# Graph attention with edge-major sums and logits on VectorE, and path weights as products of 64 rows

## The chip, the cores and the metric

The kernel runs on one core of a Trainium2 chip. The core has TensorE (PE, matrix products into PSUM), VectorE (DVE), ScalarE (ACT), GpSimd (POOL), a queue that only issues transfers (SyncE, SP), and 16 DMA engines. The metric is the device time of one execution, in microseconds (us). The kernel before takes 4437.96 us (median of 3 runs, 4437.93 to 4441.91).

## The reference

Two graph layers on 6250 nodes with 128 features and 206250 edges, sorted by their target `dst`. After each comes `x = layernorm(x + layer(x))`.

The first is attention with 8 heads of 16 features, followed by a small feed-forward network:

```python
xl = x @ W_l + b_l;  xr = x @ W_r + b_r;  ee = edge_attr_128 @ W_e
m = leaky_relu(xl[src] + xr[dst] + ee, 0.2)            # one row of 128 per edge
logits = einsum('eho,ho->eh', m, att)                  # 8 numbers per edge
exl = exp(logits - segment_max(logits, dst)[dst])
alpha = exl / segment_sum(exl, dst)[dst]
out = segment_sum(xl[src] * alpha, dst) + b_att
```

The second is a convolution. Each edge runs a small network on its 8 radial numbers, and the result is turned into four path weights of 32 features, which scale the gathered features of the source node before they are summed by target:

```python
h = gelu(gelu(radial @ W_mlp1 / sqrt(8)) @ W_mlp2 / sqrt(64))      # 64 per edge
w00, w01, w10, w11 = h @ Wp_00, h @ Wp_01, h @ Wp_10, h @ Wp_11
mid0 = [w00 * e0 * ea0, w11 * sum(e1 * ea1)];  mid1 = [w01 * e0 * ea1, w10 * e1 * ea0]
n0, n1 = segment_sum(mid0, dst), segment_sum(mid1, dst)
```

## The kernel before

The program is a chain of stages, each a block in which every engine runs a stream of its own, tied to the others by semaphores. `set_up` (0 to about 103 us) projects the nodes, stores the table `xl` and the table `xr_parts` (each value of xr split in three bf16 parts) to HBM, and makes small constants. `attention` (to about 2127 us) and `convolution` (about 2339 to 4371 us) are the two long loops over the edges. `update_nodes` and `finish_nodes` handle the nodes between and behind them.

Both loops take the edges in 403 groups of 512 (4 tiles of 128). In both, GpSimd fetches the source rows of a group with four indirect transfers (L160 in the first loop, L207 in the second), each for 128 rows. In the attention loop the rows land in a ring of 24 groups, and the gather of a group waits until the messages of the group 24 before it are made. Eight groups are gathered during the set-up.

An attention step `k` works on several groups at once. What each engine does in a step, in its order:

- TensorE: the logits of group k-3 (L602: `leaky` times `att_pad`, 8 rows of a PSUM tile that holds 12 groups), then the sums `pre_ps` of group k-1. They are feature-major, with 128 features on the partitions and 512 edges beside each other: `W_e` against the edge attributes (L613), the xr rows spread over the edges by a one-hot matrix `onehotT` (L617), and the gathered rows turned by four transposes into the same sum (L625). Then the message sums of an older group (L634), and for every twelfth group some small products for the running maximum.
- ScalarE: `fifth` = 0.2 times the sums plus 0.2 times the bias (L668), then the one-hot matrix for the messages (L672 four times, L675).
- VectorE: `onehotT` for group k (L698), adding an older group's message sums into the accumulator (L716, twice), at every twelfth group the running maximum (four scans, L737 to L763, and small pieces), the message of an older group (L774, L775), and last `leaky` of group k-1: the larger of the sums plus bias and `fifth` (L781).

Every stream is a loop whose body holds 24 steps, so an engine jumps back once in 24 steps. `wins` is 1 in this data (the narrow case), which picks L617 and one pair of L716 a step.

A convolution step makes the hidden layers on TensorE and ScalarE, the path weights `w_ps` (L1167: for each of two column halves one product with `Wp`, whose 128 rows hold two copies of the 64-row weights on the diagonal with zeros beside them), scales half of them on ScalarE (L1191), multiplies with the gathered rows on VectorE (L1243 to L1254), and sums by target on TensorE (L1160).

## Time and profile before

| | |
|---|---|
| median of 3 runs | 4437.96 us |
| the profiled execution | 4434.29 us |
| its span, first to last instruction | 4432.5 us |
| PE busy | 3346.5 us (75%) |
| DVE busy | 3107.0 us (70%) |
| ACT busy | 1756.0 us (40%) |
| POOL busy | 3211.1 us (72%) |
| mean granted TensorE clock | 0.963 |

The shares are means over stages. On the page, the line of 40 slices shows PE at 7 and DVE at 5 tenths through the first loop, and PE at 8 and DVE at 8 through the second, with POOL at 7 in both. POOL's busy time counts the 0.95 us of each indirect transfer's issue and not the 0.30 us between two of them, so its 72% is to be read with the gaps beside it. "Issue" as the reason of an idle time means that the engine waited for nothing that the profile shows. An operation on VectorE that follows another without a wait starts about 0.08 us before the other's end is recorded, so durations of neighbours overlap a little.

### The profile page before, as it was taken

Reading aid. Unit: us, or ns where it says so; the run is one execution under the profiler, and the core shown is the slowest. Engines: PE = TensorE matmul, PEld = TensorE weight load, DVE = VectorE, ACT = ScalarE, POOL = GpSimd, SP = SyncE. Lnnn points to the kernel's source line nnn. Section 1 sums busy time; section 2 is a strip of 40 time slices with the busy share of each in tenths; the row PEclk is TensorE's granted clock in tenths of the full one; section 3 lists DMA queues with packets and bytes.
Section 4 is the critical chain, followed back from the end, with each engine's and each line's share of the span. In section 5 each row is a group of like instructions: output and inputs, shape, how many; then the busy total and the mean of one; then the engine's idle time right before and its main releaser. Section 6 shows DMA issues by size and latency. Waiting matters only on the chain. (4 is left out here: it accounts for less than half of the span.)

```text
span 4432.5 us, 85281 instructions
## 1 busy us (share of the span) xinstructions
PE 3346.5 (75%) x14932; PEld 2255.2 (51%) x14932; DVE 3107.0 (70%) x9402; ACT 1756.0 (40%) x5040; POOL 3211.1 (72%) x3340
## 2 busy tenths in 40 slices
PE   2877777777777777777677777777778778788776
PEld 2444444444444444444555555555556555555555
DVE  4555555555555556556887888888888888888887
ACT  1455555555555555556432222222222222222222
POOL 3777777777777777775557777777777777777774
PEclk6999999999999999999898999999999999999999
DMA  6655555555555555553111222222222222222221
GB/s 190 182 142 141 141 143 143 142 141 142 142 142 142 144 142 139 144 142 102 60 36 50 56 56 56 56 56 56 56 56 56 56 56 56 55 56 56 56 56 51
DMA packets 395329, 430.88 MB, mean 97 GB/s; under 512 B 195075, under 2 KB 286855, under 8 KB 394904
## 3 DMA queue, kind: packets, MB, share of 16 engines
q0 software_dynamic: 103168, 211.49, 18.1%
q1 hardware_dynamic: 291576, 216.71, 18.0%
q14 instruction: 272, 2.23, 0.2%
q8 instruction: 25, 0.41, 0.0%
q10 hardware_dynamic: 288, 0.04, 0.0%
HBM read 411.11 MB, written 16.78 MB: 97 GB/s over the span
## 5 line engine op out<-in xcount | busy, mean ns | idle before, releaser
L160 POOL DMA_INDIRECT ring_rows<-xl,ring_idx x1612 | 1525.6, 946 | 552.1 <-issue 514.6
L207 POOL DMA_INDIRECT ahead_rows<-feat,ahead_idx x1612 | 1547.8, 960 | 505.4 <-issue 502.4
L1160 PE MATMUL conv_sums_ps<-conv_vals,conv_onehot 128*128 128x256 f32 x3224 | 827.7, 401 | 415.8 <-DVE conv_vals L1254 415.8
L1191 ACT ACTIVATE conv_scaled<-conv_w_ps,c_xT 128x64 f32<-128x64 f32 x1612 | 373.4, 314 | 1421.3 <-PE conv_w_ps L1167 1408.1
L1160 PEld LDWEIGHTS conv_sums_ps<-conv_vals,conv_onehot 128*128 128x128 f32 x3224 | 594.5, 194 | 641.6 <-issue 565.7
L781 DVE SCALAR_TENSOR_TENSOR attn_leaky<-attn_pre_ps,c_b_r,attn_fifth 128x512 f32<-128x512 f32 x403 | 302.0, 749 | 673.0 <-ACT attn_fifth L668 657.5
L668 ACT ACTIVATE attn_fifth<-attn_pre_ps,c_b_r 128x512 f32<-128x512 f32 x403 | 276.8, 687 | 916.2 <-PE attn_pre_ps L625 900.5
L625 PE MATMUL attn_pre_ps<-c_ident,ring_rows 128*128 128x128 f32 x1612 | 266.5, 289 | 473.3 <-DMA ring_rows<-xl,ring_idx 472.3
L625 PEld LDWEIGHTS attn_pre_ps<-c_ident,ring_rows 128*128 128x128 f32 x1612 | 176.4, 142 | 743.8 <-DMA ring_rows<-xl,ring_idx 724.3
L672 ACT ACTIVATE attn_far<-c_iota,c_dst_pos 128x128 f32<-128x128 f32 x1612 | 510.2, 389 | 0.6
L1243 DVE TENSOR_TENSOR conv_dots<-ahead_rows,c_xT 128x384 f32<-128x384 f32 x403 | 225.0, 558 | 355.2 <-DMA ahead_rows<-feat,ahead_idx 355.2
L634 PE MATMUL attn_sums_ps<-attn_msg,attn_onehot 128*128 128x136 f32 x3224 | 464.1, 290 | 11.7 <-DVE c_acc_attn L716 9.0
L613 PE MATMUL attn_pre_ps<-c_xT,c_W_e 128*128 128x512 f32 x806 | 423.5, 607 | 46.0 <-DMA attn_xr_win<-xr_parts 46.0
L602 PE MATMUL attn_logit_ps<-attn_leaky,attn_att_pad 128*96 128x512 f32 (+2 forms) x806 | 433.8, 621 | 0.0
L634 PEld LDWEIGHTS attn_sums_ps<-attn_msg,attn_onehot 128*128 128x128 f32 x3224 | 423.6, 200 | 15.2 <-issue 9.8
L1167 PE MATMUL conv_w_ps<-c_Wp,conv_hid 128*128 128x256 f32 x1612 | 423.9, 386 | 0.0
L1216 DVE TENSOR_SCALAR conv_onehot<-c_iota,c_dst_pos 128x128 f32<-128x128 f32 x1612 | 369.1, 325 | 1.4 <-DVE c_acc_conv L1206 0.8
L1167 PEld LDWEIGHTS conv_w_ps<-c_Wp,conv_hid 128*128 128x128 f32 x1612 | 315.3, 196 | 46.0 <-ACT conv_hid L1197 1.3
L675 ACT ACTIVATE attn_onehot<-attn_far,c_one 128x512 f32<-128x512 f32 x403 | 290.8, 722 | 22.1 <-ACT attn_far L672 4.8
L1177 PE MATMUL conv_hid_ps<-ahead_radial,c_mlp 16*128 16x256 f32 x806 | 281.6, 429 | 22.0 <-PEq L788 22.0
L613 PEld LDWEIGHTS attn_pre_ps<-c_xT,c_W_e 128*128 128x128 f32 x806 | 153.1, 195 | 246.8 <-issue 198.8
L775 DVE TENSOR_TENSOR attn_msg<-ring_rows,attn_turn_ps 128x512 f32<-128x512 f32 x403 | 272.0, 675 | 0.0
(168 smaller groups left out, 4377.3 us busy)
## 6 DMA issues: line engine op xcount, KB each, us to landing
c_xT<-in_attrT SPq DMA_DIRECT2D x403, 256.0 KB
attn_rel<-rel_group SPq DMA_DIRECT2D x403, 126.0 KB
ring_rows<-xl,ring_idx POOLq DMA_INDIRECT x1612
ahead_rows<-feat,ahead_idx POOLq DMA_INDIRECT x1612
ahead_radial<-in_radialT SPq DMA_DIRECT2D x806, 8.0 KB
attn_xr_win<-xr_parts SPq DMA_DIRECT2D x403, 31.5 KB
attn_limit<-limit SPq DMA_DIRECT2D x403, 16.0 KB
ahead_idx<-in_src_tiles SPq DMA_DIRECT2D x403, 2.0 KB
```

Source lines behind the costliest of these rows:

```text
L160: pool.indirect_dma_start(self.rows[:, b, t, :], None, self.q["xl"][:, :], bass.IndirectOffsetOnAxis(ap=self.idx[:, s.slot(2), j * TG + t: ...
L207: pool.indirect_dma_start(self.rows[:, k.slot(U), t, :], None, self.q["feat"][:, :], bass.IndirectOffsetOnAxis(ap=self.idx[b][:, t:t + 1], ...
L602: nc.tensor.matmul(logit_ps[0:n * H, s.slot(2), :], att_pad[:, lo:lo + n * H], leaky[:, g.slot(2), :], start=j == 0, stop=j == n - 1).then ...
L613: nc.tensor.matmul(pre_ps[:, g.slot(2), :], sb["W_e"][:, :], attrT[:, b, :], start=True, stop=False)
L625: last = nc.tensor.matmul(pre_ps[:, g.slot(2), t * P:(t + 1) * P], xl_rows[:, g.slot(NX), t, :], ident[:, :], is_transpose=True, start=Fal ...
L634: last = nc.tensor.matmul(to, onehot[:, g.slot(2), t, :], msg[:, g.slot(2), t, :, :].rearrange("p h o -> p (h o)"), start=wins > 1 or t == ...
L672: nc.scalar.activation(far[:, t, :], sb["iota"][:, :], ACT.Abs, bias=sb["dst_pos"][:, bass.ds(g.index(TG, t), 1)], scale=-1.0).then_inc(fa ...
L781: nc.vector.scalar_tensor_tensor(out=leaky[:, z.slot(2), :], in0=pre_ps[:, z.slot(2), :], scalar=sb["b_r"][:, 0:1], in1=fifth[:, z.slot(2) ...
L1160: last = nc.tensor.matmul(to, onehot[:, g.slot(2), t, :], vals[:, g.slot(2), t, :], start=wins > 1 or t == 0, stop=wins > 1 or t == TG - 1)
L1167: last = nc.tensor.matmul(w_ps[:, g.slot(2), c:TG:2, :], hid2[:, g.slot(2), c * P:(c + 1) * P], sb["Wp"][:, :, :], start=True, stop=True)
L1191: nc.scalar.activation(scaled[:, g.slot(2), t, :], w_ps[:, g.slot(2), t, 0:2 * MUL], ACT.Copy, scale=edge4[:, bass.ds(g.index(TG, t), 1), ...
L1216: last = nc.vector.tensor_scalar(onehot[:, g.slot(2), t, :], sb["iota"][:, :], sb["dst_pos"][:, bass.ds(g.index(TG, t), 1)], None, ALU.is_ ...
```

## The change

Attention's sums become edge-major: 128 edges of a tile on the partitions and 128 features beside each other. The W_e product and the xr product swap their operands and are issued in four pieces of 128 columns each. The gathered rows are already edge-major, so the four transposes go, and VectorE adds them to the sums. The bias of xr is added in the set-up, before xr is split. `leaky` is formed in place in PSUM by VectorE, from `fifth` as before, and is then multiplied with `att` and summed over each head's 16 features on VectorE. The 8 logits of each edge go to an SBUF tile `logits` for 12 groups, and TensorE transposes that tile once per 12 groups, where it multiplied with `att_pad` at every group. In the second loop the path weights are made by four products of 64 rows with 128 columns, the lower 64 rows of `hid2` and of `Wp` in one, the upper 64 in the other, on two PSUM banks, where there were two products of 128 rows with 256 columns. The readers of `w_ps` take the new layout.

```diff
-                  (att_col[:, :], q["L0_gnn_att"].rearrange("h o -> (h o)").rearrange("(p a) -> p a", a=1)),
+                  (sb["att"][:, :], q["L0_gnn_att"].rearrange("h o -> (h o)").rearrange("(a n) -> a n", a=1).partition_broadcast(P).rearrange("p a n -> p (a n)")),
                   (sb["window_row"][:, :], q["window_row"]),
-                  (sb["b_r"][:, 0:1], q["b_r_column"]),
                   (sb["W_e"][:, :], q["L0_gnn_W_e"])]
...
+                sp.dma_start(sb["b_r"][:, :], in_each("L0_gnn_b_r")).then_inc(weights_loaded, 16)
...
+                def bias(n):
+                    dve.wait_ge(xr_projected, n + 1)
+                    here = proj[:, n % 8, :].rearrange("p (t f) -> p t f", f=D)
+                    nc.vector.tensor_tensor(here, here, bc(sb["b_r"][:, :], 1, NB), ALU.add).then_inc(biased_ready, 1)
+
+                bias(0)
                 for n in range(BATCHES + 1):
+                    if n + 1 < BATCHES:
+                        bias(n + 1)
...
-        leaky = tile("leaky", [P, 2, GE])
-        att_pad = tile("att_pad", [P, 2 * ROWS - H])
+        logits = tile("logits", [P, 2, TG, ROWS])
...
-                    if live(3):
-                        g = k.back(3)
-                        s, j, n = place(g)
-                        pe.wait_ge(leaky_ready, g.uses())
-                        if j == 0:
-                            at_least(pe, max_steps, s.back(1).index(MS))
-                        lo = (B - 1 - j) * H
-                        nc.tensor.matmul(logit_ps[0:n * H, s.slot(2), :], att_pad[:, lo:lo + n * H], leaky[:, g.slot(2), :], start=j == 0, stop=j == n - 1).then_inc(logit_ready, 1)
+                    if closing(k, 3, live):
+                        s, n, g = closing(k, 3, live)
+                        pe.wait_ge(summed_ready, g.uses())
+                        at_least(pe, max_steps, s.back(1).index(MS))
+                        for t in range(TG):
+                            last = nc.tensor.transpose(logit_ps[0:n * H, s.slot(2), t * P:(t + 1) * P], logits[:, s.slot(2), t, 0:n * H], ident[:, :])
+                        last.then_inc(logit_ready, 1)
...
-                        at_least(pe, leaky_ready, g.back(2).uses())
-                        nc.tensor.matmul(pre_ps[:, g.slot(2), :], sb["W_e"][:, :], attrT[:, b, :], start=True, stop=False)
+                        at_least(pe, summed_ready, g.back(2).uses())
+                        for t in range(TG):
+                            nc.tensor.matmul(pre_ps[:, g.slot(2), t * P:(t + 1) * P], attrT[:, b, t * P:(t + 1) * P], sb["W_e"][:, :], start=t == 0, stop=False)
                         pe.wait_ge(onehotT_ready, g.uses())
-                        if wins == 1:
-                            rows = NARROW * PARTS
-                            nc.tensor.matmul(pre_ps[:, g.slot(2), :], xr_win[0:rows, b, 0, 0, :], onehotT[0:rows, g.slot(2), :], start=False, stop=False)
-                        else:
-                            for t in range(TG):
-                                cols = slice(t * P, (t + 1) * P)
+                        for t in range(TG):
+                            cols = slice(t * P, (t + 1) * P)
+                            if wins == 1:
+                                rows = NARROW * PARTS
+                                last = nc.tensor.matmul(pre_ps[:, g.slot(2), cols], onehotT[0:rows, g.slot(2), cols], xr_win[0:rows, b, 0, 0, :], start=False, stop=t == TG - 1)
+                            else:
                                 for c in range(PARTS):
-                                    nc.tensor.matmul(pre_ps[:, g.slot(2), cols], xr_win[:, b, t, c, :], onehotT[:, g.slot(2), cols], start=False, stop=False)
-                        pe.wait_ge(rows_gathered[g.slot(NX)], g.uses(NX, 16 * TG))
-                        for t in range(TG):
-                            last = nc.tensor.matmul(pre_ps[:, g.slot(2), t * P:(t + 1) * P], xl_rows[:, g.slot(NX), t, :], ident[:, :],
-                                                    is_transpose=True, start=False, stop=t == TG - 1)
+                                    last = nc.tensor.matmul(pre_ps[:, g.slot(2), cols], onehotT[:, g.slot(2), cols], xr_win[:, b, t, c, :], start=False, stop=t == TG - 1 and c == PARTS - 1)
                         last.then_inc(pre_ready, 1)
...
-                    act.wait_ge(pre_ready, g.uses())
+                    act.wait_ge(added_ready, g.uses())
                     at_least(act, leaky_ready, g.back(2).uses())
-                    nc.scalar.activation(fifth[:, g.slot(2), :], pre_ps[:, g.slot(2), :], ACT.Identity, scale=0.2, bias=sb["b_r"][:, 1:2]).then_inc(fifth_ready, 1)
+                    nc.scalar.activation(fifth[:, g.slot(2), :], pre_ps[:, g.slot(2), :], ACT.Copy, scale=0.2).then_inc(fifth_ready, 1)
...
+                    if live(2):
+                        y = k.back(2)
+                        here = pre_ps[:, y.slot(2), :]
+                        dve.wait_ge(fifth_ready, y.uses())
+                        nc.vector.tensor_tensor(here, here, fifth[:, y.slot(2), :], ALU.max).then_inc(leaky_ready, 1)
...
+                    if live(2):
+                        y = k.back(2)
+                        here = pre_ps[:, y.slot(2), :].rearrange("p (t f) -> p t f", f=D)
+                        dve.wait_ge(leaky_ready, y.uses())
+                        nc.vector.tensor_tensor(here, here, bc(sb["att"][:, :], 1, TG), ALU.mult).then_inc(weighed_ready, 1)
...
+                    if live(2):
+                        y = k.back(2)
+                        s, j, _ = place(y)
+                        if j == 0:
+                            at_least(dve, logit_ready, s.back(2).uses())
+                        dve.wait_ge(weighed_ready, y.uses())
+                        nc.vector.reduce_sum(logits[:, s.slot(2), :, j * H:(j + 1) * H], pre_ps[:, y.slot(2), :].rearrange("p (t h o) -> p t h o", t=TG, o=O),
+                                             mybir.AxisListType.X).then_inc(summed_ready, 1)
                     if live(1):
                         z = k.back(1)
-                        dve.wait_ge(fifth_ready, z.uses())
-                        at_least(dve, logit_ready, z.back(2).uses())
-                        nc.vector.scalar_tensor_tensor(out=leaky[:, z.slot(2), :], in0=pre_ps[:, z.slot(2), :], scalar=sb["b_r"][:, 0:1], in1=fifth[:, z.slot(2), :], op0=ALU.add, op1=ALU.max).then_inc(leaky_ready, 1)
+                        here = pre_ps[:, z.slot(2), :]
+                        dve.wait_ge(pre_ready, z.uses())
+                        dve.wait_ge(rows_gathered[z.slot(NX)], z.uses(NX, 16 * TG))
+                        nc.vector.tensor_tensor(here, here, xl_rows[:, z.slot(NX), :, :].rearrange("p t f -> p (t f)"), ALU.add).then_inc(added_ready, 1)
...
-        w_ps = bank("w_ps", [P, 2, TG, D])
+        w_ps = bank("w_ps", [P, 2, 2, GE])
...
-                            last = nc.tensor.matmul(w_ps[:, g.slot(2), c:TG:2, :], hid2[:, g.slot(2), c * P:(c + 1) * P], sb["Wp"][:, :, :], start=True, stop=True)
-                        last.then_inc(w_ready, 1)
+                            for half in range(2):
+                                rows = slice(half * HID, (half + 1) * HID)
+                                nc.tensor.matmul(w_ps[:, g.slot(2), half, c * D:(c + 1) * D], hid2[rows, g.slot(2), c * P:(c + 1) * P],
+                                                 sb["Wp"][rows, half, :], start=True, stop=True).then_inc(w_ready, 1)
...
-                        nc.scalar.activation(scaled[:, g.slot(2), t, :], w_ps[:, g.slot(2), t, 0:2 * MUL], ACT.Copy,
+                        nc.scalar.activation(scaled[:, g.slot(2), t, :], w_ps[:, g.slot(2), t // 2, t % 2 * D:t % 2 * D + 2 * MUL], ACT.Copy,
...
-                        to, w = vals[:, s, :, :], w_ps[:, s, :, :]
+                        to, w = vals[:, s, :, :], w_ps[:, s, :, 0:2 * D].rearrange("p a (c f) -> p a c f", f=D)
+
+                        def paired(ap):
+                            return ap.rearrange("p (a c) f -> p a c f", a=2)
```

VectorE in one step of the attention loop (a step without work on the maximum), the kernel before:

```order
L698 TENSOR_SCALAR attn_onehotT<-attn_rel,c_window_row 126x512
L703 ISA
L703 TENSOR_LOAD c_tile_block
L703 ISA x2
L82 REGISTER_ALU
L716 ISA
L716 SCALAR_TENSOR_TENSOR c_acc_attn<-attn_sums_ps,c_keep,c_acc_attn 128x136
L716 ISA
L716 SCALAR_TENSOR_TENSOR c_acc_attn<-attn_sums_ps,c_pass_on,c_acc_attn 128x136
```

and, in the same step's second half, the piece that is followed by the next step's first row:

```order
L774 COPY attn_msg<-attn_turn_ps 128x32
L775 TENSOR_TENSOR attn_msg<-ring_rows,attn_turn_ps 128x32x16
L779 REGISTER_ALU
L781 SCALAR_TENSOR_TENSOR attn_leaky<-attn_pre_ps,c_b_r,attn_fifth 128x512
L698 TENSOR_SCALAR attn_onehotT<-attn_rel,c_window_row 126x512
```

The same engine in the changed kernel, from the messages of one step to those of the next:

```order
L776 COPY attn_msg<-attn_turn_ps 128x32
L777 TENSOR_TENSOR attn_msg<-ring_rows,attn_turn_ps 128x32x16
L785 TENSOR_REDUCE attn_logits<-attn_pre_ps 128x4x8
L790 REGISTER_ALU
L792 TENSOR_TENSOR attn_pre_ps<-attn_pre_ps,ring_rows 128x512
L690 TENSOR_SCALAR attn_onehotT<-attn_rel,c_window_row 126x512
L695 TENSOR_TENSOR attn_pre_ps<-attn_pre_ps,attn_fifth 128x512
L700 ISA
L700 TENSOR_LOAD c_tile_block
...
L713 SCALAR_TENSOR_TENSOR c_acc_attn<-attn_sums_ps,c_pass_on,c_acc_attn 128x136
L720 TENSOR_TENSOR attn_pre_ps<-attn_pre_ps,c_att 128x512
```

One operation of 512 elements for `leaky` has gone, and four have come: the addition of the gathered rows (L792), the maximum (L695), the product with `att` (L720) and the sum over each head (L785). L792 is the last of a step and L695 the second of the next, with only `onehotT` between them.

TensorE at the sums of three groups in the kernel before:

```order
L602 MATMUL attn_logit_ps<-attn_leaky,attn_att_pad 56x512
L613 MATMUL attn_pre_ps<-c_xT,c_W_e 128x512
L617 MATMUL attn_pre_ps<-attn_onehotT,attn_xr_win 128x512
L625 MATMUL attn_pre_ps<-c_ident,ring_rows 128x128
L625 MATMUL attn_pre_ps<-c_ident,ring_rows 128x128 x3
```

and in the changed kernel:

```order
L612 MATMUL attn_pre_ps<-c_W_e,c_xT 128x128
L612 MATMUL attn_pre_ps<-c_W_e,c_xT 128x128 x3
L618 MATMUL attn_pre_ps<-attn_xr_win,attn_onehotT 128x128
L618 MATMUL attn_pre_ps<-attn_xr_win,attn_onehotT 128x128 x3
L599 MATMUL attn_logit_ps<-c_ident,attn_logits 56x128
L599 MATMUL attn_logit_ps<-c_ident,attn_logits 56x128 x3
```

The transposes of the gathered rows are gone and so is TensorE's wait for them; the logit product of each group has become a set of four transposes per 12 groups (of 7 in the first, as here).

## Rows read from the trace of the kernel before

**Rows 1.** Three stretches: width, busy us of each engine, PEclk, DMA share, GB/s
```profile
1000.00:1500.00 500.00, 376.75 (x1788) 224.30 (x1787) 291.06 (x717) 262.96 (x618) 378.05 (x401) 0.97 0.52 142
2080.00:2127.00 47.00, 30.45 (x164) 24.73 (x163) 36.39 (x97) 32.68 (x82) 0.00 (x0) 0.78 0.01 3
3000.00:4000.00 1000.00, 791.89 (x3175) 581.75 (x3174) 819.52 (x2784) 293.33 (x1194) 757.99 (x795) 0.98 0.23 56
```

**Rows 2.** The page's costliest groups: the two gathers
```profile
L160 POOL DMA_INDIRECT ring_rows<-xl,ring_idx x1612 | 1525.6, 946 | 552.1 <-issue 514.6
L207 POOL DMA_INDIRECT ahead_rows<-feat,ahead_idx x1612 | 1547.8, 960 | 505.4 <-issue 502.4
```

**Rows 3.** Groups by line in 1000 to 1500 us (columns as on the page)
```profile
L672 ACT ACTIVATE attn_far<-c_iota,c_dst_pos 128x128 f32<-128x128 f32 x402 | 127.2, 390 | 0.0
L634 PE MATMUL attn_sums_ps<-attn_msg,attn_onehot 128*128 128x136 f32 x800 | 115.6, 290 | 0.0
...
L613 PE MATMUL attn_pre_ps<-c_xT,c_W_e 128*128 128x512 f32 x200 | 104.5, 604 | 0.0
L781 DVE SCALAR_TENSOR_TENSOR attn_leaky<-attn_pre_ps,c_b_r,attn_fifth 128x512 f32<-128x512 f32 x101 | 75.7, 750 | 173.5 <-ACT attn_fifth L668 168.6 <-issue 4.8
L675 ACT ACTIVATE attn_onehot<-attn_far,c_one 128x512 f32<-128x512 f32 x100 | 72.2, 722 | 4.7 <-ACT attn_far L672 1.6
L668 ACT ACTIVATE attn_fifth<-attn_pre_ps,c_b_r 128x512 f32<-128x512 f32 x100 | 68.7, 687 | 222.1 <-PE attn_pre_ps L625 217.9 <-issue 4.2
L775 DVE TENSOR_TENSOR attn_msg<-ring_rows,attn_turn_ps 128x512 f32<-128x512 f32 x100 | 67.5, 675 | 0.0
L625 PE MATMUL attn_pre_ps<-c_ident,ring_rows 128*128 128x128 f32 x400 | 66.5, 289 | 123.3 <-DMA ring_rows<-xl,ring_idx 123.1
...
L617 PE MATMUL attn_pre_ps<-attn_onehotT,attn_xr_win 126*128 126x512 bf16 x100 | 38.1, 381 | 0.0
L698 DVE TENSOR_SCALAR attn_onehotT<-attn_rel,c_window_row 126x512 bf16<-126x512 bf16 x101 | 35.9, 355 | 17.1 <-issue 17.1
...
L725 DVE TENSOR_TENSOR attn_top<-attn_logit_ps,attn_top 96x512 f32<-96x512 f32 x8 | 5.5, 686 | 0.3
```

**Rows 4.** Timeline: start us, us, engine, line; back-to-back work and a hand-over
```profile
1209.26 0.74 DVE L781 SCALAR_TENSOR_TENSOR attn_leaky<-attn_pre_ps,c_b_r,attn_fifth 128x512 f32<-128x512 f32 x1
1209.92 0.34 DVE L698 TENSOR_SCALAR attn_onehotT<-attn_rel,c_window_row 126x512 bf16<-126x512 bf16 x1
...
1210.94 0.69 DVE L725 TENSOR_TENSOR attn_top<-attn_logit_ps,attn_top 96x512 f32<-96x512 f32 x1
...
1211.66 0.63 ACT L663 ACTIVATE attn_top<-attn_top 96x512 f32<-96x512 f32 x1 [1.38 <-DVE attn_top L725]
```

**Rows 5.** Timeline where VectorE's loop turns round
```profile
1058.45 0.75 DVE L781 SCALAR_TENSOR_TENSOR attn_leaky<-attn_pre_ps,c_b_r,attn_fifth 128x512 f32<-128x512 f32 x1 [3.74 <-ACT attn_fifth L668]
...
1063.46 0.35 DVE L698 TENSOR_SCALAR attn_onehotT<-attn_rel,c_window_row 126x512 bf16<-126x512 bf16 x1 [4.25 <-issue]
```

**Rows 6.** VectorE's groups by line in 0 to 160 us, the set-up
```profile
L428 DVE TENSOR_TENSOR set_proj<-set_proj,set_parts 128x512 f32<-128x512 f32 x13 | 9.1, 697 | 29.9 <-ACT set_parts L416 29.9
...
L452 DVE TENSOR_REDUCE set_widest<-set_span 1x1 f32<-1x403 f32 x1 | 0.6, 553 | 0.0
```

**Rows 7.** Timeline at the attention loop's start and end
```profile
107.61 0.52 DVE L698 TENSOR_SCALAR attn_onehotT<-attn_rel,c_window_row 126x512 bf16<-126x512 bf16 x1 [4.08 <-DMA attn_rel<-rel_group]
...
110.12 2.08 PE L613 MATMUL attn_pre_ps<-c_xT,c_W_e 128*128 128x512 f32 x2 [46.00 <-DMA attn_xr_win<-xr_parts]
...
2097.59 4.18 PE L634 MATMUL attn_sums_ps<-attn_msg,attn_onehot 128*128 128x136 f32 x16 [0.51 <-DVE attn_msg L775]
...
2126.82 0.35 DVE L716 SCALAR_TENSOR_TENSOR c_acc_attn<-attn_sums_ps,c_pass_on,c_acc_attn 128x136 f32 x1
```

**Rows 8.** Groups by line in 3000 to 3500 us, the convolution loop
```profile
L1167 PE MATMUL conv_w_ps<-c_Wp,conv_hid 128*128 128x256 f32 x397 | 104.4, 386 | 0.0
...
L1243 DVE TENSOR_TENSOR conv_dots<-ahead_rows,c_xT 128x384 f32<-128x384 f32 x100 | 55.8, 558 | 89.3 <-DMA ahead_rows<-feat,ahead_idx 89.3
```

More of the change, by code:

```diff
@@ L327, in _ @@
             def _(pe):
-                pe.wait_ge(weights_loaded, 48)
+                pe.wait_ge(weights_loaded, 64)
                 for n in range(BATCHES):
@@ L364, in _ @@
                 dve.memset(acc[:, :, :, :], 0.0)
-                dve.wait_ge(masks, 7)
+                dve.wait_ge(masks, 4)
                 dve.tensor_copy(sb["iota"][:, :], iota_i[:, :])
                 dve.tensor_copy(sb["row"][:, :], p_i[:, :])
-                dve.wait_ge(weights_loaded, 48)
+                dve.wait_ge(weights_loaded, 64)
                 for n in range(BATCHES):
@@ L413, in _ @@
                     if n < BATCHES:
-                        act.wait_ge(xr_projected, n + 1)
+                        act.wait_ge(biased_ready, n + 1)
                         at_least(act, parts_stored[n % SLOTS], n // SLOTS * 16)
@@ L1195, in body @@
                     act.wait_ge(hid2_ready, g.uses())
-                    at_least(act, w_ready, g.back(2).uses())
+                    at_least(act, w_ready, g.back(2).uses(1, 4))
                     nc.scalar.activation(hid2[:, g.slot(2), :], hid2_ps[:, 0:HE], ACT.Gelu_apprx_tanh, scale=1.0 / float(np.sqrt(HID))).then_inc(gelu2_ready, 1)
@@ L1244, in body @@
                         dve.wait_ge(scaled_ready, g.uses(1, TG))
-                        nc.vector.tensor_tensor(scal[:, :, :], w[:, :, 2 * MUL:3 * MUL], e0, ALU.mult).then_inc(products, 1)
+                        nc.vector.tensor_tensor(paired(scal[:, :, :]), w[:, :, :, 2 * MUL:3 * MUL], paired(e0), ALU.mult).then_inc(products, 1)
                         dve.wait_ge(products, g.index(PRODUCTS, 1))
@@ L1452 @@
     arrays = {k: np.ascontiguousarray(v) for k, v in a.items()
-              if k.startswith("L0") and k[len("L0_gnn_"):] not in NODE_ROWS + ("b1", "b_r")}
+              if k.startswith("L0") and k[len("L0_gnn_"):] not in NODE_ROWS + ("b1",)}
     arrays |= {
```

31 lines of the change are left out of this document (10 added, 21 removed).

## The prediction

> **What bounds the kernel now.** I read the table of stretches first. The two edge loops fill the time, from about 107 to 2127 us and from 2339 to 4371 us. In 1000 to 1500 us no engine is busy for more than 76% of the time, and in 3000 to 4000 us DVE reaches 82% [rows 1], so the bound is a pace that the busy shares don't show. The page's groups name it: 1612 indirect transfers in each loop, 0.946 and 0.960 us each, with 514.6 and 502.4 us of "issue" idle between them [rows 2], which is 0.3 us for each. In 1000 to 1500 us GpSimd ran 401 of them [rows 1], one per 1.247 us, so a group of four takes 4.99 us. In 3000 to 4000 us it ran 795, or 5.03 us a group. Everybody else waits for the rows: TensorE's transposes idle 123.1 of 500 us for the gather [rows 3], ScalarE's `fifth` 217.9 us for the transposes, and VectorE's `leaky` 168.6 us for `fifth` [rows 3]. In the second loop VectorE idles 89.3 of 500 us for gathered rows [rows 8]. The gather is issued ahead by GpSimd alone and this change doesn't touch it. So each loop has a floor of 5.0 us a step, and an edit gains nothing there unless the floor moves. It can lose, as soon as one engine needs more than 4.99 us a step.
>
> **Attention, VectorE.** 500 us hold 100.2 steps, so its 291.06 us busy [rows 1] are 2.90 us a step. An operation that follows without a wait starts before the last one's end: `leaky` starts at 1209.26, lasts 0.74, and `onehotT` starts at 1209.92 [rows 4], so each costs its duration less 0.08. Out goes `leaky`, 0.75 [rows 3], for 0.67. In come four operations on 128x512. The trace has no maximum, product or addition in place in PSUM by these operands, but near rows. The set-up's subtraction in place in PSUM takes 0.697 [rows 6], the subtraction from PSUM in this loop 0.686 and the message product 0.675 [rows 3]. `leaky` itself, with three operands, took 0.750. I take 0.69, with 0.675 and 0.75 as ends. For the sum over 16 features no row of this size exists: a reduction of 403 elements took 0.553 [rows 6], against which 109 more at the rate of the scale 403:512 give 0.70 at most. I take 0.69 again. By the Trainium skill ("VectorE: DVE Perf Modes", rules for kernel authors) a `tensor_reduce` on a hot path runs at 1x and is to be restructured away; by that page's cycle counts, 512 elements, 8 of fill and about 150 of start at 0.96 GHz, it would be 0.70 us, an estimate, which would add 4 us to the sum. So the four cost 4 x (0.69 - 0.08) = 2.44, and the step is 2.90 - 0.67 + 2.44 = 4.67 us. That alone would still hide behind 4.99.
>
> **The wait that comes with it.** In the changed order the addition of the gathered rows (L792) is the last operation of a step, and the maximum (L695) is the second of the next, with only `onehotT` between. The maximum needs `fifth` of the same group, which ScalarE can only start once the addition has ended. A hand-over from VectorE to ScalarE took 0.03 (1210.94 + 0.69 to 1211.66 [rows 4]), `fifth` takes 0.69 [rows 3], and I put the way back at 0.04. So the maximum starts 0.76 after the addition's end. `onehotT`, 0.355 [rows 3], fills 0.27 of that, and no operation can start early over the gap, so the step grows by 0.49 + 0.08 = 0.57 us, to 5.24. Queued behind the waiting maximum are the accumulations, the product, the messages and the sum, and for these wait TensorE (messages and the next sums) and GpSimd (a ring slot is free once its message is made). In the kernel before, this exchange lay under the gather's wait.
>
> **The loop's turn.** Once in 24 steps VectorE stands still for 4.25 us with no releaser (1059.20 to 1063.46 [rows 5]; in this window four such waits make 17.1 us [rows 3]). Today the ring makes up for it; a VectorE that is the bound pays it. It covers one 0.57, so (4.25 - 0.57) / 24 = 0.15 us a step. That makes 5.39 us, 0.40 above the gather's pace.
>
> **The other engines.** TensorE loses the transposes and the logit product. The W_e product was 2 passes of 512 columns, 1.05 us a step; it becomes 8 passes of 128, and 8 of 136 columns take 115.6/100 = 1.16 [rows 3], so about 1.1. The xr product of 0.38 [rows 3] becomes four, between 0.38 and 4 x 0.38 = 1.5; I take 0.5, as the columns are the same in number. With the message sums, 1.16, and small ones TensorE has about 3.0 us of work in 5.39, against 3.76 before [rows 1]. Its sums have the 4.6 us from one group's reduction to a later addition, so it hides. ScalarE keeps its work, and one wait grows: the first message of each 12 groups needs a factor that ScalarE makes behind `fifth`, four L672 and L675: 0.69 + 4 x 0.39 less overlap + 0.72 [rows 3], 2.8 to 3.0 us after the addition, while VectorE arrives after some 2.5. That is 0.4 us x 34 = 14 us.
>
> **Set-up and second loop.** The 13 additions of the bias, 13 x 0.61 = 8 us, lie in a stage where VectorE idles 29.9 us before L428 [rows 6] while stores drain, and two slow column loads become broadcasts: 0, with 5 us either way. The path weights took 104.4/100 = 1.04 us a step [rows 8]. Four products of 64 rows are 8 passes of 128 columns: 0.5 us if the two halves of the array work side by side, 1.2 if they queue. Either way TensorE, 792 of 1000 us busy [rows 1], has 1.0 us a step to spare, and the gather sets the pace: 0. ScalarE and VectorE read as many elements as before. No row shows a product on part of the array. The Trainium skill ("TensorEngine Tiling (Array Packing)", Key Properties) says that changing the tiling mode drains TensorE, here twice a step; by that rule the products would cost more than their passes, and the sum would stay the same within the 1.0 us to spare.
>
> **The sum.** The loop's first product starts at 110.1 [rows 7]. 403 steps x 5.39 = 2172, the factor waits 14, and of the tail's 47 us VectorE is idle for 47 - 36.39 = 10.6 [rows 1], which stays since the gathers are over by then. The loop ends at 110 + 2172 + 14 + 11 = 2307 instead of 2127.2 [rows 7]: +180 us. The span is 4432.5 + 180 = 4612.5, the profiled execution has 1.8 us around its span, and the median of the runs is 3.7 above the profiled one: 4618 us, 4.1% slower.
>
> **The rivals.** (1) *The gather stays the bound, no slower than before.* If VectorE's step is at most 4.99 the loop keeps its pace: 4438 us. For it: the bare work is 4.67. It decides at 0.40 us a step less than I have, which needs most of the wait for `fifth` gone, as no price of the four operations within 0.06 does it. Against it: the wait stands in VectorE's own stream, where a fuller ring can't help. (2) *TensorE's clock.* At 1.2 GHz its 3.0 us become 6.0, more than VectorE's step, which then adds up to 0.6 x 403 = 240 us; over half of the loop, 120: about 4738 us. Against it: its idle stretches would be of 1 to 2 us, and a TensorE that falls behind is busy again. The Trainium skill ("TensorE: Matmul & The Clock Gate", Part 1) has the clock follow recent activity; the row on the tail agrees with it. (3) *VectorE bounds, but cheaper:* the turn of the loop is absorbed and the operations take 0.675: 5.24 - 0.06 = 5.18, 85 us less, 4533 us. (4) *The second loop gains:* only if something other than the gather bounded it; with 5.03 us set by GpSimd I see at most 10 us from its tail, on top of (1): 4428 us.
>
> **How the numbers follow.** My forecast has 0.70, (1) 0.09, (2) 0.09, (3) 0.09, (4) 0.03. A measurement of this kernel tells about 0.2% (9 us) from no change. (2), (3) and the forecast are slower by more: 0.88. (1) is within 0.2% in most of its cases: 0.08. Faster: 0.04. The forecast's own ends: 0.675 for the four operations takes off 24 us, 0.75 adds 97; the loop's turn unpaid takes off 60. So the range is 4533 to 4720, which takes in (3) and part of (2).
>
> **What would show it.** In the attention loop's middle: VectorE over 85% busy with steps of 5.3 to 5.5 us; L695 waiting about 0.5 us for ScalarE's L668 in nearly every step; L690 idle about 4.2 us in one step of 24; the four new groups at 0.67 to 0.75 each; GpSimd waiting for `attn_msg` beyond its 0.3; TensorE no longer waiting for `ring_rows`. The second loop at 5.0 us a step with L207 the pace. Wrong, if L792 waits for gathered rows in most steps (then (1)), or if it waits for TensorE's L618 with a low granted clock (then (2)).

## The result, and the profile after

The changed kernel took 4686.62 us, the kernel before 4440.79 us on the same chip: a ratio of 1.0555 [1.0544, 1.0567], or 5.5% slower. The forecast was 4618 us, so the direction and most of the size came as worked out, and the time lies inside the range of 4533 to 4720, but 68 us more were lost than the sum held. The first three lines are from the page of the profiled execution after: the span, then PE's granted clock in 40 slices, then the attention loop's gather.

```profile
span 4685.9 us, 92721 instructions
PEclk6677766777667666666689899999999999999998
L160 POOL DMA_INDIRECT ring_rows<-xl,ring_idx x1612 | 1522.4, 944 | 751.5 <-issue 474.7
```

The gather took 0.944 us each time instead of 0.946 [rows 2], but the idle time before it rose from 552.1 [rows 2] to 751.5 us, and only 474.7 of that is its own issue time, where it had been 514.6 of 552.1. Nearly all of the loss lies in the attention loop: its last accumulation ends at 2375.3 us instead of 2127.2, and from there to the last values of the second loop the changed kernel loses only 2.5 us more (4367.5 to 4618.0 us). These are the stretches that answer to [rows 1] (columns: length, then busy time and count of PE, PEld, DVE, ACT and POOL, the granted clock, DMA share and GB/s), the third for the whole loop:

```profile
1000.00:1500.00 500.00, 351.31 (x1914) 314.10 (x1914) 420.07 (x916) 228.84 (x558) 339.83 (x361) 0.69 0.47 128
3000.00:4000.00 1000.00, 829.82 (x3981) 545.06 (x3980) 822.11 (x2786) 296.56 (x1194) 757.58 (x796) 0.94 0.23 56
107.00:2375.00 2268.00, 1579.23 (x8585) 1407.48 (x8585) 1893.37 (x4117) 1025.88 (x2488) 1489.68 (x1578) 0.68 0.46 125
```

In the first stretch POOL ran 361 transfers, so a step of four took 5.54 us instead of 4.99. VectorE rose from 291 to 420 us busy. In the second stretch POOL ran 796, where it had run 795. The groups of the first stretch (busy us, mean ns of one | idle just before them):

```profile
L695 DVE TENSOR_TENSOR attn_pre_ps<-attn_pre_ps,attn_fifth 128x512 f32<-128x512 f32 x90 | 63.0, 700 | 35.5 <-ACT attn_fifth L663 35.5
L720 DVE TENSOR_TENSOR attn_pre_ps<-attn_pre_ps,c_att 128x512 f32<-128x512 f32 x90 | 62.1, 690 | 0.0
L792 DVE TENSOR_TENSOR attn_pre_ps<-attn_pre_ps,ring_rows 128x512 f32<-128x512 f32 x90 | 61.9, 688 | 0.0
L785 DVE TENSOR_REDUCE attn_logits<-attn_pre_ps 128x32 f32<-128x512 f32 x90 | 61.4, 682 | 0.0
L663 ACT ACTIVATE attn_fifth<-attn_pre_ps 128x512 f32<-128x512 f32 x91 | 54.3, 597 | 259.7 <-DVE attn_pre_ps L792 259.7
```

The addition L792 never waited for gathered rows here: VectorE no longer waits for the gather. Who waits for whom is in the tables of VectorE's and GpSimd's waits over the whole loop (total us, times, longest):

```profile
DVE attn_pre_ps L695 <- ACT attn_fifth L663: 158.9, 386, 0.7
DVE c_acc_attn L713 <- issue: 114.3, 319, 0.7
DVE attn_onehotT L690 <- PE attn_pre_ps L618: 22.8, 9, 2.7
DVE attn_msg L776 <- PE attn_sums_ps L629: 20.1, 18, 2.7
DVE attn_onehotT L690 <- issue: 16.5, 5, 3.5
DVE c_acc_attn L704 <- issue: 7.2, 30, 0.2
POOL ring_rows L160 <- DVE attn_msg L777: 246.2, 164, 3.1
```

The first line is the wait that the forecast named. The second it did not have. It stands ahead of the accumulation, whose address is a number that VectorE first loads from a table (`block_of`, a `value_load`). In the order of time:

```profile
1207.57 0.68 DVE L792 TENSOR_TENSOR attn_pre_ps<-attn_pre_ps,ring_rows 128x512 f32<-128x512 f32 x1
1207.83 0.94 POOL L160 DMA_INDIRECT ring_rows<-xl,ring_idx  x1 [3.05 <-DVE attn_msg L777]
1208.16 0.34 DVE L690 TENSOR_SCALAR attn_onehotT<-attn_rel,c_window_row 126x512 bf16<-126x512 bf16 x1
1208.28 0.60 ACT L663 ACTIVATE attn_fifth<-attn_pre_ps 128x512 f32<-128x512 f32 x1 [5.23 <-DVE attn_pre_ps L792]
1208.91 0.70 DVE L695 TENSOR_TENSOR attn_pre_ps<-attn_pre_ps,attn_fifth 128x512 f32<-128x512 f32 x1 [0.41 <-ACT attn_fifth L663]
1209.96 0.36 DVE L713 SCALAR_TENSOR_TENSOR c_acc_attn<-attn_sums_ps,c_keep,c_acc_attn 128x136 f32 x1 [0.35 <-issue]
```

`fifth` starts 0.03 us after the addition's end, the maximum 0.03 us after the end of `fifth`, and the accumulation 0.35 us after the maximum's end, with nothing to wait for. GpSimd had waited 3.05 us for the ring slot that the message product L777 frees, and 246.2 us in the whole loop: the gather now waits for VectorE, where VectorE had waited for the gather. The loop's 2268 us are 1893 us of VectorE's work, 159 for `fifth`, 121.5 (114.3 + 7.2) ahead of the accumulations, 39 (22.8 + 16.5) at the turns of the loop, 20 for message sums, and 35 in small waits and at the loop's ends.

### The profile page after: what moved, and what is told of

The parts are those of the page before. It is cut to its first block and busy times, and to the rows that moved or that the text cites. A ratio compares the mean times of both kernels' runs of the same rounds, so it can differ in the third digit from the quotient of the medians.

```text
span 4685.9 us, 92721 instructions
## 1 busy us (share of the span) xinstructions
PE 3472.9 (74%) x17893; PEld 2677.3 (57%) x17893; DVE 3825.7 (82%) x10620; ACT 1728.0 (37%) x5040; POOL 3209.8 (68%) x3337
## 5 line engine op out<-in xcount | busy, mean ns | idle before, releaser
L160 POOL DMA_INDIRECT ring_rows<-xl,ring_idx x1612 | 1522.4, 944 | 751.5 <-issue 474.7
L612 PE MATMUL attn_pre_ps<-c_W_e,c_xT 128*128 128x128 f32 x3224 | 697.6, 386 | 271.2 <-DVE attn_logits L785 224.9
L612 PEld LDWEIGHTS attn_pre_ps<-c_W_e,c_xT 128*128 128x128 f32 x3224 | 621.9, 287 | 317.1 <-issue 227.9
L663 ACT ACTIVATE attn_fifth<-attn_pre_ps 128x512 f32<-128x512 f32 x403 | 240.7, 597 | 1199.7 <-DVE attn_pre_ps L792 1199.7
L695 DVE TENSOR_TENSOR attn_pre_ps<-attn_pre_ps,attn_fifth 128x512 f32<-128x512 f32 x403 | 281.9, 700 | 159.5 <-ACT attn_fifth L663 158.9
L1180 PEld LDWEIGHTS conv_w_ps<-c_Wp,conv_hid 64*128 64x128 f32 x3224 | 225.5, 198 | 153.7 <-issue 152.4
L1180 PE MATMUL conv_w_ps<-c_Wp,conv_hid 64*128 64x128 f32 x3224 | 304.7, 310 | 0.0
L1186 PE MATMUL conv_hid_ps<-conv_hid,c_mlp 128*128 128x256 f32 x806 | 285.3, 436 | 1.8 <-ACT conv_hid L1214 1.8
L720 DVE TENSOR_TENSOR attn_pre_ps<-attn_pre_ps,c_att 128x512 f32<-128x512 f32 x403 | 278.4, 691 | 0.8
L792 DVE TENSOR_TENSOR attn_pre_ps<-attn_pre_ps,ring_rows 128x512 f32<-128x512 f32 x403 | 277.2, 688 | 0.2 <-PE attn_pre_ps L618 0.2
L785 DVE TENSOR_REDUCE attn_logits<-attn_pre_ps 128x32 f32<-128x512 f32 x403 | 274.8, 682 | 0.4
## 6 DMA issues: line engine op xcount, KB each, us to landing
attn_xr_win<-xr_parts SPq DMA_DIRECT2D x403, 31.5 KB
```

What stands on the lines that cost most here:

```text
L160: pool.indirect_dma_start(self.rows[:, b, t, :], None, self.q["xl"][:, :], bass.IndirectOffsetOnAxis(ap=self.idx[:, s.slot(2), j * TG + t: ...
L612: nc.tensor.matmul(pre_ps[:, g.slot(2), t * P:(t + 1) * P], attrT[:, b, t * P:(t + 1) * P], sb["W_e"][:, :], start=t == 0, stop=False)
L1180: nc.tensor.matmul(w_ps[:, g.slot(2), half, c * D:(c + 1) * D], hid2[rows, g.slot(2), c * P:(c + 1) * P], sb["Wp"][rows, half, :], start=T ...
L1186: nc.tensor.matmul(hid2_ps[:, 0:HE], sb["mlp2"][:, :], hid1[:, g.slot(2), :], start=True, stop=True).then_inc(hid2_ready, 1)
```

## The experiments

| kernel | us | ratio to the kernel before |
|---|---|---|
| changed kernel | 4686.62 | 1.0555 [1.0544, 1.0567] |
| table load ahead of the maximum | 4541.07 | 1.0229 [1.0212, 1.0246] |
| addition ahead of the head sum | 4472.20 | 1.0078 [1.0062, 1.0095] |
| both | 4469.97 | 1.0074 [1.0057, 1.0091] |
| without the product with `att` | 4468.77 | 1.0064 [1.0047, 1.008] |
| half the gather, changed kernel | 4686.41 | 1.0558 [1.054, 1.0575] |
| half the gather, kernel before | 3948.62 | 0.8895 [0.888, 0.8909] |
| half the gather, both edits | 4360.91 | 0.9825 [0.9807, 0.9842] |
| W_e products twice | 4688.71 | 1.0559 [1.0541, 1.0577] |
| second loop's change alone | 4439.57 | 1.0004 [0.9995, 1.0014] |

Each was timed beside the kernel before on the same chip. Diffs are against the changed kernel where nothing else is said.

The kernels with half the gather, and the one without the product, leave out part of the work and serve the timing alone.

**The table load ahead of the maximum** (`e1_load_first`). Theory: the load stands behind the waiting maximum in VectorE's own stream, so it only starts when that goes. Rival: the gap belongs to the accumulation.

```diff
+                    loaded = [[dve.value_load(sb["tile_block"][0:1, ...]) for w in range(wins)] for n in messages(...)]
                     if live(2):
                         dve.wait_ge(fifth_ready, y.uses())
                         nc.vector.tensor_tensor(here, here, fifth[...], ALU.max)
-                        block_of = [dve.value_load(sb["tile_block"][0:1, ...]) for w in range(wins)]
```

> In each attention step VectorE reads the block number (the register load ahead of L713) before the maximum instead of behind it. Theory A (VectorE's own stream bounds the loop: 4.73 us busy a step, 0.39 waiting for ScalarE, 0.30 of issue idle ahead of the accumulations, 0.10 at the loop's turn; TensorE's clock costs nothing): the 0.30 goes, at most 403 x 0.30 = 121 us, so about 4570 us. Rival B (TensorE at a granted clock of 0.69 is about as long as VectorE's step, 5.1 us at its lower level): the gap turns into VectorE waiting for TensorE's sums, and less than half of it is gained, over 4625 us. Rival C (the gap is the cost of the first accumulation itself): no change, 4687 us.

Measured: 4541.07 us, 146 us less than the changed kernel. The maximum, now L697, still waits, and the accumulation L714 follows it directly:

```profile
1208.61 0.35 DVE L690 TENSOR_SCALAR attn_onehotT<-attn_rel,c_window_row 126x512 bf16<-126x512 bf16 x1
1209.37 0.70 DVE L697 TENSOR_TENSOR attn_pre_ps<-attn_pre_ps,attn_fifth 128x512 f32<-128x512 f32 x1 [0.41 <-ACT attn_fifth L663]
1209.97 0.35 DVE L714 SCALAR_TENSOR_TENSOR c_acc_attn<-attn_sums_ps,c_keep,c_acc_attn 128x136 f32 x1
```

The accumulation starts 0.60 us after the maximum instead of 1.05 us. That is the gap of 0.35 and the overlap of some 0.08 that a gap prevents: over the 349 gaps, 121.5 + 349 x 0.08 = 149 us, against 146 measured. The forecast of this run had left the overlap out, with at most 121. The trace also records the load itself (DVEq is VectorE's sequencer, which hands it its instructions), first in the changed kernel, then with the load moved (durations in ns, then first and last start in us):

```profile
L700 DVEq TENSOR_LOAD <-c_tile_block x1: 309/309/309, 1209.0 to 1209.0; - x1
L691 DVEq TENSOR_LOAD <-c_tile_block x1: 305/305/305, 1207.1 to 1207.1; - x1
```

In the changed kernel the load starts 0.1 us behind the maximum's start at 1208.91. With the load moved it starts at 1207.1, before `onehotT` does, and is long done when the accumulation is due. The load's place was the cause, and the rival is out.

**The addition ahead of the head sum** (`e2_add_first`). With the sum over 16 features (L785) behind the addition, ScalarE has 0.6 us more to make `fifth` before the maximum is due.

```diff
+                    if live(1):
+                        nc.vector.tensor_tensor(here, here, xl_rows[...], ALU.add).then_inc(added_ready, 1)
                     if live(2):
                         nc.vector.reduce_sum(...)
-                    if live(1):
-                        nc.vector.tensor_tensor(here, here, xl_rows[...], ALU.add).then_inc(added_ready, 1)
```

> VectorE adds the gathered rows of group k-1 before it sums group k-2 over the heads, so that ScalarE's fifth lies beside the 0.61 us of the sum. Theory A: the wait of the maximum (0.39) and the lost overlap (0.08) go, 0.47 x 403 = 190 us, so about 4500 us; the issue gap ahead of the accumulations stays. Rival B: TensorE gets the summed signal 0.6 us later and at its lower clock can't keep a step of 5.1 us, so VectorE waits for pre_ps or the message sums and the time stays over 4590 us.

Measured: 4472.20 us, 214 us less than the changed kernel. The first line is the maximum's group in 1000 to 1500 us, with no idle time ahead; the second is a wait over the whole loop:

```profile
L695 DVE TENSOR_TENSOR attn_pre_ps<-attn_pre_ps,attn_fifth 128x512 f32<-128x512 f32 x102 | 70.0, 686 | 0.0
DVE c_acc_attn L713 <- issue: 80.7, 301, 0.6
```

The whole wait for `fifth` goes, as the forecast's mechanism says. The gap ahead of the accumulation shrinks from 0.36 (114.3/319) to 0.27 us (80.7/301) and stays. The trace says why (the load's row is from the view of its source line):

```profile
1209.54 0.60 ACT L663 ACTIVATE attn_fifth<-attn_pre_ps 128x512 f32<-128x512 f32 x1 [1.71 <-DVE attn_pre_ps L784]
1210.28 0.69 DVE L695 TENSOR_TENSOR attn_pre_ps<-attn_pre_ps,attn_fifth 128x512 f32<-128x512 f32 x1
L700 DVEq TENSOR_LOAD <-c_tile_block x1: 314/314/314, 1210.3 to 1210.3; - x1
1211.22 0.36 DVE L713 SCALAR_TENSOR_TENSOR c_acc_attn<-attn_sums_ps,c_keep,c_acc_attn 128x136 f32 x1 [0.25 <-issue]
```

`fifth` ends at 1210.14, while `onehotT` still runs, so the maximum starts on time. The load stands behind the maximum's wait even so: it starts only after the end of `fifth`, and the accumulation some 0.92 us later, with the maximum alone to cover that time. In the kernel before, the load stood behind the wait of `leaky`, but `leaky` and `onehotT` both ran between that wait and the accumulation, 0.92 us from the start of `leaky` to the accumulation (1209.26 to 1210.18), and in about half of the steps the gap is near 0.1 us. The table of its waits has only 58 longer ones:

```profile
DVE c_acc_attn L716 <- issue: 23.5, 58, 0.7
```

The changed order puts `onehotT` ahead of the maximum, so the load has one operation less as cover. With the 159 us of waits, the 31 us of overlap that they prevented (386 x 0.08) and the 34 us by which the gap shrank, the edit would give 224 us. It gave 214, more than the 190 expected, which had left out the gap. Its step is 5.00 us (400 transfers in the stretch), level with the gather's pace.

**Both edits** (`e3_both`).

> Both edits together. Theory A: VectorE's step would be 4.73 + 0.10 = 4.83 us, under the gather's 4.99, so the gather is the floor again: 4435 to 4470 us, level with the kernel before, with VectorE waiting for gathered rows. Rival B: TensorE's 5.1 us at the lower clock bound the loop and the time stays at 4490 us or more. If neither the gather nor TensorE is a floor (rival D), the step is 4.83 and the time about 4395 us.

Measured: 4469.97 us, no better than the second edit alone. The addition's group in 1000 to 1500 us shows why:

```profile
L785 DVE TENSOR_TENSOR attn_pre_ps<-attn_pre_ps,ring_rows 128x512 f32<-128x512 f32 x100 | 69.2, 692 | 33.1 <-DMA ring_rows<-xl,ring_idx 30.3 <-PE attn_pre_ps L618 2.7
```

It waits for gathered rows again, and the stretch holds 401 transfers, as before. This is the gather's floor. The profiled span is still 31.5 us above that of before: 7 us because the last gather is issued later (2085.9 against 2079.0), 21 us because 69.3 us instead of 48.1 pass from there to the end of the last accumulation, and some 3 us behind it. In that tail VectorE has its longer steps to work off with no gather to hide them: it is busy for 51.1 of the 69.3 us, against 37.4 of 48. No run tested what a shorter tail would give.

**Without the product with `att`** (`e6_no_att`), the logits' weights being left out: VectorE's work gets 0.6 us shorter and every wait stays where it was.

> The changed kernel without the product with att (that part of the logits is left out), so one of the four new VectorE operations is gone. Theory A: the step falls by 0.61 us from 5.55 to 4.94, under the gather's 4.99, so about 403 x 0.56 = 225 us less, 4460 to 4475 us, with VectorE just beginning to wait for gathered rows. Rival B (TensorE at its lower clock is at 5.1 us): 4500 us or more.

Measured: 4468.77 us. One operation of 0.69 us less brings back the floor (400 transfers in the stretch), though the two stalls are still there, 37.9 and 31.7 us in 500:

```profile
DVE attn_pre_ps L695 <- ACT attn_fifth L663: 37.9, 94, 0.5
DVE c_acc_attn L713 <- issue: 31.7, 89, 0.7
```

So the stalls don't cost time by themselves, only on top of the four operations. The changed step is 5.54 - 4.99 = 0.55 us above the floor, and any 0.55 us of VectorE's stream will do, work as well as waiting.

**Half of the gather**: two of four transfers a step, the other rows zero, in the changed kernel (`e7_half_after`), in the kernel before (`e8_half_before`), and in the version with both edits (`e9_half_both`).

```diff
-        for t in range(TG):
+        for t in range(TG // 2):
-                        dve.wait_ge(rows_gathered[...], z.uses(NX, 16 * TG))
+                        dve.wait_ge(rows_gathered[...], z.uses(NX, 8 * TG))
```

> The changed kernel with only two of the four row gathers of each attention group (the other half of the rows are zeros set once in the set-up, some 10 us), so GpSimd's pace falls from 4.99 to 2.5 us a step. Theory A: VectorE bounds, nothing is gained in the loop: 4670 to 4705 us. Rival F (the gather, or its sharing of the ring and of SBUF with VectorE, still sets the pace in part): under 4650 us.

> The kernel before with the same two of four gathers in the attention loop. Theory A: the gather was its floor at 4.99 us a step, so it falls to the next engine, TensorE with 3.76 us of work a step and the exchange TensorE, ScalarE, VectorE, 3.9 to 4.2 us: 320 to 440 us less, 4000 to 4130 us. Rival G (the floor was something else that runs at 5 us): within 20 us of 4450.

> The kernel of the third experiment (register load and addition moved forward) with only two of the four row gathers of each attention group. Theory A: that kernel's 4470 us stood on the gather's pace of 4.99 us a step, while VectorE's own step is its 4.50 us busy plus about 0.2 of waits, 4.7 us; without the gather's floor it falls by some 0.25 to 0.3 x 403 = 100 to 120 us, to 4350 to 4375 us, still far above the 3949 us of the kernel before with the same half gathers. Rival B (TensorE, granted about 0.8, was a second floor near 4.99): over 4430 us.

Measured: 4686.41, 3948.62 and 4360.91 us. The stretch 1000 to 1500 us of the three, in that order:

```profile
1000.00:1500.00 500.00, 355.25 (x1911) 316.71 (x1911) 419.57 (x916) 228.72 (x556) 169.71 (x180) 0.67 0.39 104
```

```profile
1000.00:1500.00 500.00, 471.28 (x2416) 303.83 (x2415) 385.76 (x963) 352.66 (x832) 254.92 (x270) 0.99 0.58 156
```

```profile
1000.00:1500.00 500.00, 335.23 (x2277) 297.33 (x2278) 478.65 (x1089) 271.99 (x661) 201.92 (x215) 0.87 0.47 124
```

The edit also clears the ring in the set-up, which starts the loop 2 to 4 us later. The changed kernel gains nothing from half the transfers: the gather isn't its bound. The kernel before gains 490 us (320 to 440 were expected), which shows that the gather was. Its step falls to 500/135 = 3.70 us, and TensorE is then busy for 471 of 500 us, so it is likely the next bound. With both edits the step is 500/107.5 = 4.65 us, with VectorE busy for 479 of 500. So without the gather's floor the edge-major form costs 412 us more than the feature-major one even in its better order, and the floor hides nearly all of that. No version tried beats the kernel before with the whole gather in it.

**The W_e products twice** (`e5_pe_twice`), the second set replacing the first: if TensorE's fallen clock cost time, more work on it would cost more.

```diff
-                        for t in range(TG):
-                            nc.tensor.matmul(pre_ps[...], attrT[...], sb["W_e"][:, :], start=t == 0, stop=False)
+                        for again in range(2):
+                            for t in range(TG):
+                                nc.tensor.matmul(pre_ps[...], attrT[...], sb["W_e"][:, :], start=t == 0, stop=again == 0 and t == TG - 1)
```

> The changed kernel with the four W_e products of each group issued twice, the second set replacing the first. TensorE's work grows by 1.1 us a step at 2.4 GHz, 2.1 at 1.2 GHz. Theory A (VectorE bounds, TensorE and its clock have slack): within 20 us of the changed kernel's 4687, and the granted clock rises above 0.69 in the attention loop because TensorE is busier. Rival B (the low clock costs time by itself): with a higher clock the message sums and pre_ps come earlier and the time falls below 4660. Rival B2 (TensorE is a co-bound): the time grows by over 60 us.

Measured: 4688.71 us, the same as the changed kernel.

```profile
1000.00:1500.00 500.00, 358.30 (x2640) 326.48 (x2639) 419.32 (x917) 227.86 (x555) 338.71 (x360) 0.91 0.48 128
L613 PE MATMUL attn_pre_ps<-c_W_e,c_xT 128*128 128x128 f32 x1443 | 216.3, 312 | 67.0 <-DVE attn_logits L787 66.8
```

The granted clock rose from 0.69 to 0.91, and TensorE's busy time went only from 351 to 358 us although it ran 2640 products instead of 1914. The W_e products of a step took 2.4 us (216.3/90) instead of 1.7, the other products got shorter, and neither moved the time.

**The second loop's change alone** (`e4_conv_alone`), in the kernel before.

```diff
-                            last = nc.tensor.matmul(w_ps[:, g.slot(2), c:TG:2, :], hid2[:, ...], sb["Wp"][:, :, :], start=True, stop=True)
+                            for half in range(2):
+                                rows = slice(half * HID, (half + 1) * HID)
+                                nc.tensor.matmul(w_ps[:, g.slot(2), half, ...], hid2[rows, ...], sb["Wp"][rows, half, :], start=True, stop=True)
```

> The kernel before with only the second loop's change (four products of 64 rows on two PSUM banks). Theory A: the gather sets the second loop at 5.03 us a step, so the time is that of the kernel before within 5 us, about 4443 us, and the products take less of TensorE. Rival E (changing the array's tiling mode drains TensorE twice a step and the products become late): the loop is 0.1 us a step or more longer, over 4480 us.

Measured: 4439.57 us, no effect. From this run, 3000 to 4000 us:

```profile
3000.00:4000.00 1000.00, 831.66 (x3977) 544.73 (x3975) 820.02 (x2778) 297.63 (x1194) 757.98 (x795) 0.94 0.23 56
L1169 PE MATMUL conv_w_ps<-c_Wp,conv_hid 64*128 64x128 f32 x1592 | 152.3, 313 | 0.0
L1160 PE MATMUL conv_sums_ps<-conv_vals,conv_onehot 128*128 128x256 f32 x1589 | 444.7, 428 | 168.1 <-DVE conv_vals L1260 167.5 <-issue 0.6
L1249 DVE TENSOR_TENSOR conv_dots<-ahead_rows,c_xT 128x384 f32<-128x384 f32 x199 | 111.1, 558 | 178.3 <-DMA ahead_rows<-feat,ahead_idx 178.3
```

The path weights fell from 1.04 to 0.77 us a step (152.3/199). But the granted clock fell too, from 0.98 to 0.94, TensorE's whole busy time rose from 792 to 832 us, and VectorE waits for gathered rows as before. No idle time stands ahead of the four products, so the drain that the rival expected doesn't show there. Whether the slower products around them come from the clock or from the change of shape was not found.

## Why the prediction was right, and where it fell short

*The floor.* Both loops stood on the gather's 4.99 and 5.03 us a step. Right for the first loop: half the transfers take 490 us from the kernel before and none from the changed one. In the second loop VectorE's waits for gathered rows bear it out, but no run took transfers away there.

*VectorE's work.* The four new operations were put at 0.69 us; they took 0.700, 0.690, 0.682 and 0.688. The step's work came to 1893/403 = 4.70 us, where the sum has 4.67 and 0.08 for the overlap that the stall takes: 21 us less than forecast over 403 steps, though it holds some 28 us of overlap lost at the gaps that the sum didn't have. The Trainium skill's warning that `tensor_reduce` runs at 1x ("VectorE: DVE Perf Modes", rules for kernel authors) held in its size: 0.682 us measured, 0.70 by its cycles, an estimate. The sum over each head was no slower than the other three operations.

*The wait for `fifth`.* The place, releaser and cause were right, as the second experiment shows by removing it. The size was too high: 159 us instead of 403 x 0.49 = 197. The term took 0.69 us for `fifth`, from the operation with a bias. The change makes it a copy with a scale alone, which took 0.597 us. The diff shows that the operation changes, and the forecast kept the old row's duration.

*The step that failed: what stands between the maximum and the accumulation.* The sum has no term there. It priced VectorE's operations and took what stands between them as free, as the kernel before had only 23.5 us of such gaps in its loop. The table load was in the code, and `onehotT`'s move ahead of the maximum was in the change. Together they cost 121.5 us of gaps and some 28 us of lost overlap, and undoing the load's place gave 146 back. This alone is larger than the whole shortfall.

*The loop's turn.* 39 us instead of 60. VectorE stood still at 14 turns, 2.3 to 3.5 us each, where the forecast had 403/24 = 16.8 turns of 4.25 us, less the 0.57 that each covers. Here is one, between the last addition of a turn and the next `onehotT`:

```profile
1036.87 0.69 DVE L792 TENSOR_TENSOR attn_pre_ps<-attn_pre_ps,ring_rows 128x512 f32<-128x512 f32 x1
1039.88 0.35 DVE L690 TENSOR_SCALAR attn_onehotT<-attn_rel,c_window_row 126x512 bf16<-126x512 bf16 x1 [2.32 <-PE attn_pre_ps L618]
1040.15 0.69 DVE L695 TENSOR_TENSOR attn_pre_ps<-attn_pre_ps,attn_fifth 128x512 f32<-128x512 f32 x1
```

The stall is 2.32 us instead of 4.25, and the maximum behind it doesn't wait, as forecast. The page names TensorE's L618 here, but the same stall stands under "issue" at other turns. Why it got shorter wasn't tested.

*Factor wait.* 14 us were put down; VectorE's waits in the loop show none for it. *Tail and small waits:* 55 us, where the forecast had 25 with that wait. Those are the 20 us for message sums and the 35 us of small waits and ends.

*Together:* -21 for the work, -38 for `fifth`, +121 for the load, -21 for the turns and +30 for the rest make +71 us, where the loop ended 68 us later than forecast. The other 3 us are its start, counted from 107 here and from 110 in the forecast. So 80 us too much stood against 151 too little, and part of the nearness to 4618 is luck: with the other terms as forecast, the missing term alone would have put the time at 4618 + 121 = 4739 us, above the range.

*The signs.* VectorE was busy 84% of the stretch instead of over 85%, the step was 5.54 us instead of 5.3 to 5.5, and L695 waited 0.39 us a step (35.5/90) instead of about 0.5. L792 waited neither for gathered rows nor, but for 0.2 us, for TensorE, so neither sign of being wrong came.

*Set-up and second loop, put at nothing:* +0.7 us at the first `onehotT`, +2.5 us from the attention loop's end to the second loop's. Right, and the run with the second loop's change alone bears the latter out.

*TensorE.* Its work was put at 3.0 us a step and took 3.9 (351.31/90.2), since its clock fell to 0.69 as rival (2) said. The trace has the clock at 1.2 GHz for 63% of the loop, more than the half that the rival took. The price that the rival put on it, 120 us more than the forecast, wasn't there: VectorE's waits name TensorE for 46 us in the whole loop, 23 of them at the turns, and the run with the W_e products twice takes the same time at 0.91. So 4686.62 lies near that rival's 4738 and not by its mechanism. Rival (1), 4438, needed the wait for `fifth` gone, and with it gone the time is 4472.20, so its condition was nearly enough.

## What to carry to other kernels

When an edit makes an in-order engine the bound, price what the engine's own stream does between operations, register and address loads above all: they cost nothing under another engine's floor, and once that floor is gone they cost what the operations beside them don't cover. A load placed behind a semaphore wait starts only when that wait is over, so put it ahead of the wait, or count the work that stands between the wait and the load's user. And when one resource sets the pace, a stage's excess counts only above it: here VectorE's step was 0.55 us too long, and one wait or one operation of that size, taken away, gave back 214 or 218 of the 246 us.

## What the runs showed of the hardware

- *A register load behind a wait.* A load of one number from SBUF into a register of VectorE's sequencer took 0.31 us. In the stretch 1000 to 1500 us of the changed kernel, of `e2_add_first` and of `e6_no_att` it started 0.145 us after the end of `fifth` (median of 90, 101 and 101 steps), whether VectorE itself idled then or not, and the accumulation that uses the number started 0.93 us after the load's start. Moved ahead of the wait, the load was done long before and the gap was gone.
- *TensorE's clock.* With TensorE busy for 351 of 500 us, mostly in products of 128 and 136 columns, the granted clock was 0.69 on average, between the levels of 1.2 and 2.4 GHz. With 377 of 500 us busy it had been 0.97 [rows 1]. With 358 us busy in 2640 products it was 0.91. The Trainium skill ("TensorE: Matmul & The Clock Gate", Part 1) has the clock follow recent activity; these three rows don't contradict that. But with only 328 us busy, in `e2_add_first`, it was 0.85, so busy time alone doesn't order them, and a lower clock lengthens the busy time itself (a W_e product took 386 ns at 0.69 and 312 at 0.91). Which property of the work decides was not found.
- *Products on 64 rows.* Eight passes of 64 rows and 128 columns took 0.77 us of busy time a step, where four passes of 128 rows and 256 columns had taken 1.04. The products around them got slower, 401 to 428 ns each for the sums.
- *ScalarE* took 0.687 us for 128x512 from PSUM as Identity with a scale and a bias column, and 0.597 us as Copy with a scale alone.
